# A Mamba-style image layer on one core: the output norm with a mean product and VectorE arithmetic, later loads of the next directions, sums and turns in pieces

### What is the reference?

```
y = local_reverse(ys[0], 8) + local_reverse(ys[1], 8, column_first) \
  + local_reverse(ys[2][::-1], 8) + local_reverse(ys[3][::-1], 8, column_first)   # (b, 192, 4096)
y = ((y - mean(y)) / sqrt(var(y) + 1e-5) * out_norm_w + out_norm_b) * silu(z)     # over the 192 channels
x = shortcut * skip_scale + y @ out_proj_w.T
xl = layernorm(x) ; h = conv3x3(gelu(conv3x3(xl))) ; h = h * channel_attention(h)
x = x * skip_scale2 + h
t = tokens(x) ; t = t + linear_attention(layernorm(t)) ; t = t + fp8_ffn(layernorm(t))
```

### What was edited?

The four centring products a tile become two with a matrix of 1/192, which give the mean alone; VectorE subtracts it (`center_y`, into a new buffer YC) and ScalarE squares from there. VectorE's scaling becomes a product with norm_w and the reciprocal root (read from PSUM), and then adds norm_b and multiplies by z, which GpSimd did. TensorE asks for the mean one tile ahead. SyncE issues the z loads ahead of the next entry's directions. GpSimd's sums go in four pieces of 1024 positions, and the turns in eight pieces of 512: those of the first half still stand ahead of the token stage, and of the second half three stand behind the token stage's loop and five in the FFN's. Two small buffers share storage (xn and tok) to make room for YC.

```diff
# SyncE
             def body(b, more):
-                if more:
-                    load_y_first(b + 1, 0)
                 for t in range(NT):
                     sp.wait_ge(S.gated, done(b * NT + t - 1))
                     sp.dma_start(Z[:, t % 2, :, :], a.zs[b, :, :, tile(t)]).then_inc(z_loaded[t % 2], 16)
                 if more:
+                    load_y_first(b + 1, 0)
                     load_y_last(b + 1, 0)
# TensorE
-                def center_y(t):
-                    n = b * NT + t
-                    pe.wait_ge(S.acc_made, done(b * 2 + 2))
-                    pe.wait_ge(S.y_normed, done(n - 1))
-                    for out_half in range(2):
-                        for in_half in range(2):
-                            src = ACC[0:HALF, in_half, tile(t)].rearrange("p (w i j) -> p i w j", w=WS, i=WS)
-                            last = mm(ps[0:HALF, t % 2 * 2 + out_half, :], center2[:, int(in_half != out_half), :],
-                                      src, start=(in_half == 0), stop=(in_half == 1))
-                    last.then_inc(S.y_centered, 1)
+                def mean_y(t):
+                    n = b * NT + t
+                    pe.wait_ge(S.acc_made, done((b * 2 + 2) * NT))
+                    pe.wait_ge(S.y_centered, done(n - 1))
+                    for half in range(2):
+                        src = ACC[:, half, tile(t)].rearrange("p (w i j) -> p i w j", w=WS, i=WS)
+                        last = mm(ps[0:HALF, t % 2, :], mean2[:, :], src, start=(half == 0), stop=(half == 1))
+                    last.then_inc(S.y_meaned, 1)
...
+                mean_y(0)
                 for i in range(NT + 3):
-                    if i < NT:
-                        center_y(i)
+                    if i + 1 < NT:
+                        mean_y(i + 1)
# ScalarE
-                        go(SQ[:, i % 2, :].rearrange("p (h t) -> p h t", h=2),
-                           ps[0:HALF, i % 2 * 2:i % 2 * 2 + 2, :], ACT.Square).then_inc(S.y_squared, 1)
+                        go(SQ[:, i % 2, :], YC[:, i % 2, :], ACT.Square).then_inc(S.y_squared, 1)
...
-                        rstd(n, 4, RS[:, i % 2, :], HALF, S.y_log, S.y_rstd)
+                        rstd(n, 4, ps[0:HALF, 2 + i % 2, :], HALF, S.y_log, S.y_rstd)
# VectorE
-            def turn_y(b, h):
+            def turn_y(b, h, g):
...
-                v.tensor_tensor(turned(ACC[:, h, :]), turned(Y[:, 0, :]),
-                                Y[:, 1, :].rearrange("p (wg hg s) -> p hg wg s", wg=WS, hg=WS),
+                rows = lambda r: r.rearrange("p (w i j) -> p w i j", i=WS, j=WS)
+                v.tensor_tensor(rows(ACC[:, h, tile(g)]), rows(Y[:, 0, tile(g)]),
+                                Y[:, 1, :].rearrange("p (w g j i) -> p g w i j", w=WS, g=WS, j=WS)[:, g],
                                 ALU.add).then_inc(S.acc_made, 1)
+            def center_y(b, t):
+                n = b * NT + t
+                dve.wait_ge(S.y_meaned, done(n + 1))
+                dve.wait_ge(S.y_normed, done(n - 1))
+                dve.wait_ge(S.y_squared, done(n - 1))
+                for half in range(2):
+                    src = ACC[:, half, tile(t)].rearrange("p (w i j) -> p i w j", w=WS, i=WS)
+                    last = v.tensor_tensor(
+                        YC[:, t % 2, half * PT:(half + 1) * PT].rearrange("p (i w j) -> p i w j", i=WS, w=WS), src,
+                        ps[0:HALF, t % 2, :].rearrange("p (i w j) -> p i w j", i=WS, w=WS), ALU.subtract)
+                last.then_inc(S.y_centered, 1)
...
+                    if i + 1 < NT:
+                        center_y(b, i + 1)
                     if i < NT:
                         dve.wait_ge(S.y_rstd, done(n + 1))
                         dve.wait_ge(S.out_projected, done(n - 1))
                         for half in range(2):
-                            last = v.tensor_tensor(YN[:, i % 2, half, :], ps[0:HALF, i % 2 * 2 + half, :],
-                                                   RS[:, i % 2, :], ALU.mult)
+                            part = slice(half * PT, (half + 1) * PT)
+                            last = v.scalar_tensor_tensor(YN[:, i % 2, part], YC[:, i % 2, part],
+                                                          norm_w[:, half:half + 1], ps[0:HALF, 2 + i % 2, :],
+                                                          ALU.mult, ALU.mult)
                         last.then_inc(S.y_normed, 1)
                         dve.wait_ge(S.y_normed, done(n + 1))
+                        dve.wait_ge(z_loaded[i % 2], done((b * 4 + i // 2 + 1) * 16))
                         for half in range(2):
-                            v.tensor_scalar(YN[:, i % 2, half, :], YN[:, i % 2, half, :], norm_w[:, half:half + 1],
-                                            norm_b[:, half:half + 1], ALU.mult, ALU.add).then_inc(S.y_scaled, 1)
+                            part = slice(half * PT, (half + 1) * PT)
+                            last = v.scalar_tensor_tensor(YN[:, i % 2, part], YN[:, i % 2, part],
+                                                          norm_b[:, half:half + 1], Z[:, i % 2, half, :],
+                                                          ALU.add, ALU.mult)
+                        last.then_inc(S.gated, 1)
...
                 if more:
-                    turn_y(b + 1, 0)
+                    for g in range(NT):
+                        turn_y(b + 1, 0, g)
...
-                    if i == 5 and more:
-                        turn_y(b + 1, 1)
+                if more:
+                    for g in range(3):
+                        turn_y(b + 1, 1, g)
...
                     if i + 1 < NT:
                         attentiosum(i + 1)
+                    if more and i < NT - 3:
+                        turn_y(b + 1, 1, 3 + i)
# GpSimd
-                nc.gpsimd.tensor_tensor(Y[:, 0, :], Y[:, 0, :], Y[:, 2, ::-1], ALU.add).then_inc(S.y_sum02, 1)
+                for c in range(NC):
+                    last = nc.gpsimd.tensor_tensor(Y[:, 0, c * T:(c + 1) * T], Y[:, 0, c * T:(c + 1) * T],
+                                                   backward(Y[:, 2, :], c), ALU.add)
+                last.then_inc(S.y_sum02, 1)
...
             def body(b, more):
-                for t in range(NT):
-                    n = b * NT + t
-                    pool.wait_ge(S.y_scaled, done(n * 2 + 2))
-                    pool.wait_ge(z_loaded[t % 2], done((b * 4 + t // 2 + 1) * 16))
-                    nc.gpsimd.tensor_tensor(YN[:, t % 2], YN[:, t % 2], Z[:, t % 2], ALU.mult) \
-                        .then_inc(S.gated, 1)
```

More of the change, by code:

```diff
@@ L55 @@
 f_centered f_squared f_log f_var y1_made up_done h8_made o1_made down_done x_rstd y_rstd t_rstd
-f_rstd bias_ready y_scaled xs_made o2_made y2_made passed u_loaded0 u_loaded1 skip_loaded
-bc_stored bc_loaded0 bc_loaded1 bc_loaded2 bc_loaded3 dd_stored rep_loaded0 rep_loaded1 a_picked
-skipped added hc_dve hc_pool out_stored0 out_stored1 x3_loaded0 x3_loaded1
+f_rstd bias_ready xs_made o2_made y2_made passed u_loaded0 u_loaded1 skip_loaded bc_stored
+bc_loaded0 bc_loaded1 bc_loaded2 bc_loaded3 dd_stored rep_loaded0 rep_loaded1 a_picked skipped
+added hc_dve hc_pool out_stored0 out_stored1 x3_loaded0 x3_loaded1 y_meaned
 """
@@ L727, in phase_outputs @@
         center, mean = sb("center", [C, C]), sb("mean", [C, C])
-        center2, mean2 = sb("center2", [HALF, 2, HALF]), sb("mean2", [HALF, HALF])
+        mean2 = sb("mean2", [HALF, HALF])
         head_mask, ident = sb("head_mask", [C, C]), sb("ident", [C + 1, C + 1])
@@ L752, in phase_outputs @@
         Z = sb("z", [HALF, 2, 2, PT])
-        SQ, RS, YN = sb("sq", [HALF, 2, 2 * PT]), sb("rs", [HALF, 2, PT]), sb("yn", [HALF, 2, 2, PT])
-        SQ1, RS1, XN = sb("sq1", [C, 2, PT]), sb("rs1", [C, 2, PT]), sb("xn", [C, 2, PT])
+        SQ, YC, YN = (sb(n, [HALF, 2, 2 * PT]) for n in ("sq", "yc", "yn"))
+        SQ1, RS1 = sb("sq1", [C, 2, PT]), sb("rs1", [C, 2, PT])
+        xn_tok = sb("xn_tok", [128, 2 * PT])
+        XN = xn_tok[0:C, :].rearrange("p (s t) -> p s t", s=2)
+        tok = xn_tok[:, 0:8 * (C + 1)].rearrange("p (s t) -> p s t", s=2)
         pooled, hidden, att = sb("pooled", [C, NT]), sb("hidden", [3, 1]), sb("att", [C, 1])
-        tok = sb("tok", [128, 2, 4 * (C + 1)])
         gram, gk, kv, kvf, proj = (sb(n, [C + 1, C + 1]) for n in ("gram", "gk", "kv", "kvf", "proj"))
@@ L761, in phase_outputs @@
         ps = ctx.enter_context(nc.psum_tensor("p3_ps", [128, 8, PT], F32))
-        loads = [(center, a.center), (mean, a.mean), (center2, a.center2), (mean2, a.mean2), (head_mask, a.head_mask),
+        loads = [(center, a.center), (mean, a.mean), (mean2, a.mean2), (head_mask, a.head_mask),
                  (ident, a.ident), (w_out, a.w_out), (norm_w, a.norm_w), (norm_b, a.norm_b), (skip1, a.skip1),
@@ L794, in load_y_first @@
                 n = b * 2 + h
-                sp.wait_ge(S.acc_made, done(n))
+                sp.wait_ge(S.acc_made, done(n * NT))
```

(34 more changed lines are left out.)

### Where does the old version spend its time?

The page is one execution under the profiler, slowest core; times in us unless marked ns, Lnnn a source line. Parts: engine busy times, 40 slices in busy tenths (PEclk is TensorE's granted clock), DMA queues, the critical chain, the costliest instruction groups (busy, mean ns, idle before and its releaser), DMA issues. The chain is left out here.

```text
span 13611.5 us, 117723 instructions
## 1 busy us (share of the span) xinstructions
PE 8791.2 (65%) x25048; PEld 2468.4 (18%) x25048; DVE 11321.1 (83%) x7704; ACT 7116.5 (52%) x9476; POOL 9943.9 (73%) x4196
## 2 busy tenths in 40 slices
PE   3333666666666666666666666666666663777777
PEld 1111111111111111111111111111111110222223
DVE  6666899999999999999999999999999996334333
ACT  4444555555555555555555555555555552444444
POOL 0000899999999999999999999999999996221220
PEclk6666777777777777777777777777777776888888
DMA  3333877877778778777877778788778785232330
GB/s 97 108 104 104 182 170 176 180 176 179 178 173 180 177 174 180 175 171 178 180 176 179 175 176 179 175 178 179 172 174 179 176 181 126 71 78 61 83 78 24
DMA packets 581968, 2062.08 MB, mean 151 GB/s; under 512 B 82550, under 2 KB 87542, under 8 KB 566774
## 3 DMA queue, kind: packets, MB, share of 16 engines
q1 hardware_dynamic: 581366, 2056.97, 66.0%
HBM read 1599.50 MB, written 457.18 MB: 151 GB/s over the span
## 5 line engine op out<-in xcount | busy, mean ns | idle before, releaser
L698 POOL TENSOR_TENSOR dBu<-rep,BC 128x1024 f32<-128x1024 f32 x3072 | 7157.2, 2355 | 1455.8 <-DMA rep<-dd_dram 1405.8
L494 PE MATMUL py<-hC,fold 128*32 128x512 f32 x12288 | 2957.3, 860 | 2582.2 <-POOL hC L705 2469.0
L543 ACT ACTIVATE pd<-rep,a_now 128x1024 f32<-128x1024 f32 x3072 | 3420.6, 1113 | 1226.5 <-DVE hC L666 996.9
L658 DVE TENSOR_TENSOR_SCAN pd<-pd,carry,dBu 128x1024 f32<-128x1024 f32 x1536 | 3596.0, 2341 | 0.0
L705 POOL TENSOR_TENSOR hC<-h,BC 128x1024 f32<-128x1024 f32 x1024 | 2401.5, 2345 | 457.5 <-DVE h L658 411.4
L666 DVE TENSOR_TENSOR hC<-pd,BC 128x1024 f32<-128x1024 f32 x2048 | 2508.1, 1225 | 181.1 <-DVE pd L658 44.5
L658 DVE TENSOR_TENSOR_SCAN h<-pd,carry,dBu 128x1024 f32<-128x1024 f32 x768 | 1797.9, 2341 | 0.0
L555 ACT ACTIVATE carry<-pd 128x1 f32<-128x1 f32 x1536 | 262.1, 171 | 2677.8 <-DVE hC L666 2612.9
L494 PEld LDWEIGHTS py<-hC,fold 128*32 128x32 f32 x12288 | 515.4, 137 | 4792.5 <-POOL hC L705 3203.9
L658 DVE TENSOR_TENSOR_SCAN pd<-pd,dBu 128x1024 f32<-128x1024 f32 x512 | 1168.0, 2281 | 50.3 <-issue 44.8
L1264 POOL TENSOR_TENSOR p_yn<-p_yn,p_z 96x1024 f32<-96x1024 f32 x64 | 149.8, 2346 | 1192.0 <-DMA p_z<-zs_dram 775.4
(11 more groups left out here) (142 smaller groups left out, 9176.8 us busy)
## 6 DMA issues: line engine op xcount, KB each, us to landing
rep<-dd_dram SPq DMA_DIRECT2D x1024, 768.0 KB, 12.2
BC<-bc_dram SPq DMA_DIRECT2D x2048, 256.0 KB, 9.2
u_dram<-p_u SPq DMA_DIRECT2D x64, 1536.0 KB, 15.2
u<-u_dram SPq DMA_DIRECT2D x128, 768.0 KB, 5.5
dd_dram<-LG SPq DMA_DIRECT2D x256, 384.0 KB, 4.4
dd_dram<-RL SPq DMA_DIRECT2D x256, 384.0 KB, 3.0
y_dram<-y SPq DMA_DIRECT2D x256, 384.0 KB, 11.2
p_y<-y_dram SPq DMA_DIRECT2D x64, 1536.0 KB, 13.9
```

The costliest lines, as they stand in the source:

```text
L494: last = mm(py[32 * g:32 * g + 32, t2(t)], fold[:, :], hC[:, j % 2 * 3 + g, t2(t)], start=(j % 4 == 0), stop=(j % 4 == 3), skip_group_chec ...
L543: go(pd[:, i % 2, :], rep[:, half, 0, g, :], ACT.Exp, scale=a_now[:, i:i + 1]).then_inc(S.exped, 1)
L658: v.tensor_tensor_scan(dst, pd[:, i % 2, :], dBu[:, i % 4, :], carry[:, i:i + 1] if c else 0.0, ALU.mult, ALU.add).then_inc(S.scanned, 1)
L698: nc.gpsimd.tensor_tensor(dBu[:, i % 4, :], rep[:, half, 1, g, :], BC[:, s, 0, r, :], ALU.mult).then_inc(S.dbu, 1)
```

### What were the times without the change?

| | before |
|---|---|
| median of 3 runs | 13606.55 us (13604.83 to 13621.68) |
| profiled execution | 13613.26 us, its span 13611.5 us |
| busy, share of the span | PE 65%, DVE 83%, ACT 52%, POOL 73% |
| mean granted TensorE clock | 0.755 |
| output phase, slices 35 to 40 of 40: PE, tenths | 6, 3, 7, 7, 7, 7 |
| output phase: VectorE, GpSimd, tenths | 334333 and 221220 (last six slices) |

### Did it help?

Run time went down by 2.2%.

| | before | after |
|---|---|---|
| median of 4 runs | 13608.40 us | 13310.83 us (13307.69 to 13314.25) |
| ratio, 95% interval | | 0.9777 (0.9766 to 0.9789) |
| profiled execution's span | 13611.5 us | 13312.5 us |

The changed kernel is 297.6 us faster; 13365 us were forecast, with a range of 13290 to 13455. The page of the kernel after, its first two parts: the scan slices look as before, and the output phase starts at slice 35 again. Before, TensorE's row reads 7 in each of the slices 35 to 40; the 6 and the 3 are slices 33 and 34.

What follows compares the result with a forecast made beforehand. The prediction took the output phase's chain of waits to set the end. Its terms, 129 + 110 - 24 + 39, summed to 254 us saved; with some given back to handoffs and z's latency, it forecast 13365 us, range 13290 to 13455.

Steps and rivals of the forecast that it cites:

- the z wait: Output phase, seven entries: gating finds z behind three large loads, chain stands 18.36 us; asking z first saves 129 us.
- the tile's step: Norm stage: TensorE's products set it; four fewer centring instructions cut 8.60 us to 6.9, 110 us over eight entries.
- The start and the drain: Norm stage's ends: centring adds a VectorE hop and second mean product at the start, drain gains nothing; minus 24 us.
- The rival in which TensorE, with VectorE in its loop, falls back to the lower clock: Norm stage: TensorE not kept busy, step 14.9 us, kernel slower at 13842 us; chance of slower 0.04.
- the turn's 7.57 us: Token stage's chain: second half's turn stands there; splitting it into eight pieces gains 5.5 us in seven entries, 39 us.
- the five pieces in the FFN: FFN's VectorE chain: five turn pieces near 0.95 us each enter it and cost about half of themselves.
- the sum of 254 us: Output phase: total predicted saving, 129 + 110 - 24 + 39 us, before handoffs and z's own latency give some back.

### Why it came out as it did

The change took 298 us off 13608 us, and the norm stage gave most of it: over the eight batch entries it fell by 233 us, the token stage by 90, while the convolution and FFN stages grew by 10 and 12. The two main causes are z's loads, issued ahead of the next entry's directions (110 us of the norm stages with that reorder alone), and half as many centring products (104 us, by making the mean products twice).

**z behind the directions.** The prediction had the z wait at 18.4 us in seven entries, 129 us. The mechanism was right and the size too large. In one entry of the kernel before, z's first load landed 24.9 us after its issue, behind three loads of 1536 KB, and 6.0 us after it with z asked for first. With the order of loads changed alone, the norm stages fell by 110 us and the whole by 98. The chain's 18.36 us overstate what the wait costs, since an undisturbed norm stage was only 16.7 us shorter than a middle one (84.8 and 101.5 us) and 12.1 shorter than the first. A stage without the wait, in the same trace, was the better measure.

**The centring products.** The prediction took TensorE to set the tile's step, 8.60 us before and 6.9 after, and 110 us for it. The trace shows 6.90, with TensorE busy for 28 of 28 us at the granted clock 1.00, its level of 2.4 GHz. With the mean products made twice the step returned to 8.61 us and the norm stages cost 104 us more. VectorE fitted in: its centring, scaling and gating took 0.68 to 0.75 us an operation, and it was busy for 22.93 of those 28 us.

**The start and the drain.** This term missed. The prediction took off 3 us an entry, 24 us, for a hop over VectorE and a second mean product ahead of the first square. The last entry, which had no z wait before either, fell from 84.8 to 69.2 us, 15.6 or 125 over eight; less the 104 of the products this leaves a gain of 21 us. The hop is there, but the mean of the next tile is made ahead. The chain shows that the first projection begins 14.1 us after the last entry's first product where it took 18.5 before: with four centring products a tile TensorE had three tiles' worth of them ahead of that projection, twelve products, where it now has four tiles' worth of two, eight; the stage began at a lower granted clock both times (0.66 in its first 5.5 us, and 0.58 in its first 6.2). No run separates how much of the 21 us is the order and how much the gating's move off GpSimd; that stays open. The rival in which TensorE, with VectorE in its loop, falls back to the lower clock did not come about: a middle stretch of the stage was granted 1.00.

**The turn and the sums.** This missed too. The prediction had the turn's 7.57 us as all that would leave the token stage, let the five pieces in the FFN cost half of themselves, and came to 39 us (its own terms, 7.57 less half of five times 0.95, give 5.2 us an entry and 36). The token stage lost 12.8 us in a middle entry, from 53.2 to 40.4, and two causes share it. With the turn whole and back in its place, token stages took 68 us more (9.7 an entry) and the kernel about 60: more than 7.57, because the two products behind the stop took 2.02 us each at a granted clock of 0.50 instead of 0.87. The five pieces in the FFN are free: at the same granted clock of 0.88 an FFN stage took 54.97 us with them and 54.95 without, with VectorE busy for 37.0 and 32.2 us. They fill its waits. With GpSimd's sums whole, the token stages took 39.5 us more and the kernel about 57, as the convolution stages' end stops in the same way (15 us). The cause is the step that the prediction left out: VectorE's fused operation on two SBUF tensors takes 0.73 us alone, and 5.56 us when it began inside GpSimd's 8.84 us sum, ending 0.56 us after it; the product behind it again took 2.02 us at a granted clock of 0.50. The Trainium skill's page "SBUF — State Buffer", section "Who interferes with whom", states it as a rule: a VectorE instruction with two SBUF inputs and a GpSimd instruction that reads SBUF take one shared port in turn, for the whole instruction. The trace agrees: an operation with one tensor in PSUM took its usual 0.69 us beside the same sum. Sums in pieces, as the only edit to the kernel before, brought 27 us, and 3.6 of the middle entry's 12.8.

**The parts don't add up.** Loads reordered alone gave 98 us; put back in the changed kernel, the old order cost some 200 us by ratios and 182 by the profiles. With the order put back the late z holds VectorE (133 us of waiting), and GpSimd, free of the gating, sums beside it, so that gating operations went from 745 to 986 ns in the mean. Likewise, sums in pieces gave 27 us on the kernel before and 57 in the changed one. The late load of the directions pushes the sums further into the token stage (with whole ones it grew by 20 us, of which 9 stand in the stopped operations), and pieces take most of that away. So the sum of 254 us, and the forecast of 13365 us that allowed some of it to be given back, were too cautious, through misses that partly cancelled: z was put 19 us too high and the products 6, the start and drain 45 too low, and the turn with the sums 29 (39 against 90 - 10 - 12 = 68). That the time fell within the range is in part luck, since misses of both signs stand in the sum.

**The stages that grew.** The prediction gave the convolution stages no term, and they grew by 10 us. Of these, 5.5 stand in the first fused operation of each entry, which ends that stage: now a piece of GpSimd's sums runs beside it, and it took 0.9 to 2.7 us in six entries instead of 0.7. The FFN stages grew by 12 us, and their length goes with the clock granted in their first 20 us: 55.0 us at 0.83, 56.1 at 0.76, 57.4 to 58.1 at 0.68 or 0.69, 59.2 at 0.67. The last entry aside (62.6 us in both kernels), five of seven began at 0.83 before, and none in the changed kernel. Why that clock fell stays open, and so does the rest of the convolutions' 10 us.

### What carries over to other kernels?

Where an in-order queue loads both what is needed now and what is needed in the next round, ask for the near one first, and price the wait against a round that lacks it rather than by one entry of the chain. When work moves between VectorE and GpSimd, look at which operations have two SBUF operands and what will then run beside them: a long GpSimd instruction stopped them until its end here, and cutting it up cost little (9.8 us for 8.8). Put a filler piece of work where its engine waits in every step, and judge each part of a change in the kernel that has the rest, since here one edit was worth 98 us in one setting and about twice as much in the other.

### What did the runs show of the hardware?

A VectorE operation with two SBUF tensors lasted 5.56 us instead of 0.73 beside a whole GpSimd sum, and up to 2.9 us beside sums in pieces; up to 6.8 us was seen, and every one that began inside a whole sum ended 0.55 to 0.56 us after it. GpSimd's add of 4096 columns took 8.8 us whole; a piece of 1024 columns took 2.3 to 2.4 us alone and up to 2.8 when such a VectorE operation ran beside it, 9.8 us for four in the mean. The turn, a VectorE add with short strided runs, took 1.07 us for 512 columns in pieces and 7.6 us for 4096 whole, where an add of two SBUF tensors without strides took 0.69 for 512. After VectorE's 7.6 us turn had left TensorE waiting, a product took 2.02 us at a granted clock of 0.50 against 0.87 at 0.99 in the steady steps.
